# A decoder layer on one core: another order of the attention segments, four residual buffers, and the row maxima sent by ScalarE

### What is the reference?

```python
x = x + self_attention(layernorm(x), causal=True)        # Wq, Wk, Wv, Wo, bo
x = x + cross_attention(layernorm(x), ctx)               # Wq, bq, Wkv, bkv, Wo, bo
tokens = layernorm(x) * gamma + beta
top1 = argmax(tokens @ gate.T);  rank = place of the token in its expert's queue
h = gelu(einsum('ech,ehi->eci', dispatch, wi));  y = einsum('eci,eih->ech', h, wo)
out = x + prob(top1) * (rank < 512) * y[top1, rank]
```

### What was edited?

The segments run in the order self 0, 1, 2, cross 0, self 3, cross 1, 2, 3 in place of self 0, 1, cross 0, 1, self 2, 3, cross 2, 3; stacks, values and semaphores go by the parity of the place in that order (`PAR`, `TURN`) and not of the sequence. All fills of the next segment are put by one rule into steps 0 to 3 of the present one, those of the segment before into steps 2 and 3. The residual rows have four buffers, so all four sequences are loaded at the start; the value tiles are packed at 17 columns a head, with the 32 columns that a matmul reads overlapping the next head. The two transfers of a job's maxima are issued by ScalarE at slot 21, after that slot's exponential, and no longer by SyncE at slot 20.

```diff
-SEGMENTS = [(a, 2 * pair + p) for pair in range(B // 2) for a in range(2) for p in range(2)]
+SEGMENTS = [(0, 0), (0, 1), (0, 2), (1, 0), (0, 3), (1, 1), (1, 2), (1, 3)]
+PAR = {seg: n % 2 for n, seg in enumerate(SEGMENTS)}
+TURN = {seg: n // 2 for n, seg in enumerate(SEGMENTS)}
+VS, VW = HD + 1, H * (HD + 1) + HD
...
-AT_MAX, AT_MAX_MOVE = 19, 20
+AT_MAX, AT_MAX_MOVE, AT_MAX_SEND = 19, 20, 21
...
-    put(0, 6, ("lnx", 1))
-    put(0, 13, ("xT", 1), 2)
-    put(1, 6, ("qk", 1), 2)
-    put(2, 6, ("rT", 1), 2)
-    put(3, 6, ("v", 1), 2)
-    for s, (a, b) in enumerate(SEGMENTS):
+    for s in range(len(SEGMENTS) + 1):
         at = G * s
-        if a == 0:
-            put(at + 5, 12, ("kc", b), 2)
-            put(at + 6, 3, ("oT", b, 0), 1)
-            put(at + 6, 6, ("o", b, 0))
-            put(at + 6, 8, ("lny", b))
-            put(at + 7, 0, ("yT", b), 2)
-            put(at + 7, 6, ("qc", b), 2)
-            put(at + 7, 13, ("vc", b), 2)
-        else:
-            if b + 2 < B:
-                put(at + 4, 7, ("lnx", b + 2))
-                put(at + 4, 14, ("xT", b + 2), 2)
-                put(at + 5, 4, ("qk", b + 2), 2)
-                put(at + 5, 12, ("rT", b + 2), 2)
-                put(at + 6, 8, ("v", b + 2), 2)
-            put(at + 6, 11, ("oT", b, 1), 2)
-            put(at + 7, 0, ("o", b, 1), 5)
-            put(at + 7, 7, ("fin", b))
-            put(at + 8, 6, ("tT", b), 2)
-            put(at + 8, 10, ("logit", b))
-            put(at + 8, 13, ("rank", b))
+        if s + 1 < len(SEGMENTS):
+            a, b = SEGMENTS[s + 1]
+            if a == 0:
+                put(at, 4, ("lnx", b))
+                put(at, 11, ("xT", b), 2)
+                put(at, 16, ("qk", b), 3)
+                put(at + 2, 1, ("rT", b), 3)
+                put(at + 3, 2, ("v", b), 3)
+            else:
+                put(at, 2, ("lny", b))
+                put(at, 10, ("yT", b), 2)
+                put(at + 2, 1, ("qc", b), 3)
+                put(at + 2, 11, ("kc", b), 3)
+                put(at + 3, 5, ("vc", b), 3)
+        if s > 0:
+            a, b = SEGMENTS[s - 1]
+            put(at + 2, 4, ("oT", b, a), 2)
+            put(at + 2, 9, ("o", b, a), 3)
+            if a == 1:
+                put(at + 2, 14, ("fin", b))
+                put(at + 3, 8, ("tT", b), 2)
+                put(at + 3, 12, ("logit", b))
+                put(at + 3, 15, ("rank", b))
...
@@ sync
-                elif job_at(w[1], AT_MAX_MOVE):
-                    max_job(job_at(w[1], AT_MAX_MOVE))
...
@@ scalar
+            def max_job(j):
+
+                a, b, g = j
+                k = JOBS.index(j)
+                moved(act, ("max", j))
+                for part in range(2):
+                    act.dma_start(qst[PAR[a, b]][SROWS + part:SROWS + part + 1, GH * g:GH * g + GH, :].rearrange("p h (t c) -> p (h t) c", c=P),
+                                 mrow[16 * part:16 * part + 16, k % 2, :]).then_inc(d_max[PAR[a, b]][g], 16)
...
+                    if job_at(slot, AT_MAX_SEND):
+                        max_job(job_at(slot, AT_MAX_SEND))
```

More of the change, by code:

```diff
@@ L149, in __init__ @@
         self.ring, self.score, self.exp, self.split, self.norm, self.bias = {}, {}, {}, {}, {}, {}
+        self.norms = []
         for w in walk():
@@ L155, in __init__ @@
                         self.norm[f] = len(self.norm)
+                        self.norms.append(f)
                         if f[0] != "fin":
@@ L259, in build @@
             kst = [sba(f"kst{p}", [P, H, S], BF16) for p in range(2)]
-            V = [sba(f"v{p}", [P, T, H, 2 * HD]) for p in range(2)]
-            xb = [sba(f"xb{n}", [P, T, D]) for n in range(3)]
+            V = [sba(f"v{p}", [P, T, VW]) for p in range(2)]
+            xb = [sba(f"xb{n}", [P, T, D]) for n in range(B)]
             rot = sba("rot", [P, T, 2 * D])
@@ L281, in build, with v_rows @@
         x_lo = sb("x_lo", [P, 2, C, CAP], F32R)
+        def v_rows(p, t0, t1):
+            return V[p][:, t0:t1, 0:H * VS].rearrange("p t (h d) -> p t h d", d=VS)
         yg, rg = (k[:, :, :].rearrange("p h s -> p (h s)").bitcast(F32).rearrange("p (n d) -> p n d", n=B * T) for k in kst)
@@ L298, in build @@
         d_wqkv = sem("d_wqkv")
-        d_x = [sem(f"d_x{n}") for n in range(3)]
+        d_x = [sem(f"d_x{n}") for n in range(B)]
         c_ready, v_ready, z_ready = sem("c_ready"), sem("v_ready"), sem("z_ready")
@@ L315, in build @@
         pv_full, pv_moved = sem("pv_full"), sem("pv_moved")
-        res_ready, d_res = sem("res_ready"), two("d_res")
+        res_ready, d_res = sem("res_ready"), [sem(f"d_res{b}") for b in range(B)]
         tokg_ready, tok_ready = sem("tokg_ready"), sem("tok_ready")
@@ L382, in stack_full @@
         def stack_full(a, b):
-            return ((b // 2) * 2 + a + 1) * 16 * (1 + len(Q_PLACES))
+            return (TURN[a, b] + 1) * 16 * (1 + len(Q_PLACES))
         def max_rows_sent(j):
             a, b, g = j
-            return ((b // 2) * 2 + a) * 32 + 32
+            return TURN[a, b] * 32 + 32
         @block.sync
@@ L394, in stack_places @@
             def stack_places(f):
-                p = f[1] % 2
+                p = PAR[0 if f[0] == "rT" else 1, f[1]]
                 if f[0] == "rT":
@@ L427, in stack_part @@
                     sent.append((done, stack_full(a, f[1])))
[L429 to L436, removed]
             def load_rows(b):
-                sp.dma_start(xb[b % 3][:, :, :], x[b].rearrange("(t p) d -> p t d", p=P)).then_inc(d_x[b % 3], 16)
+                sp.dma_start(xb[b][:, :, :], x[b].rearrange("(t p) d -> p t d", p=P)).then_inc(d_x[b], 16)
             def load_ctx(b):
@@ L458, in fill @@
                     sp.wait_ge(res_ready, b + 1)
-                    sp.dma_start(resid[b].rearrange("(t p) d -> p t d", p=P), xn[b % 2][:, :, :]).then_inc(d_res[b % 2], 16)
-                    if b + 3 < B:
-                        load_rows(b + 3)
+                    sp.dma_start(resid[b].rearrange("(t p) d -> p t d", p=P), xn[cnt.norm[f] % 2][:, :, :]).then_inc(d_res[b], 16)
             load_rows(0)
@@ L479, in _ @@
                              tok[:, :, :]).then_inc(d_zero, 16)
+            load_rows(3)
             for w in walk():
@@ L529, in _ @@
             pool.memset(tok[:, :, :], 0.0).then_inc(z_ready, 1)
-            for v in V:
-                pool.memset(v[:, :, :, HD:2 * HD], 1.0).then_inc(v_ready, 1)
-            pool.wait_ge(v_ready, 2)
+            for p in range(2):
+                pool.memset(v_rows(p, 0, T)[:, :, :, HD:VS], 1.0).then_inc(v_ready, 1)
+                pool.memset(V[p][:, :, H * VS:VW], 1.0).then_inc(v_ready, 1)
+            pool.wait_ge(v_ready, 4)
             pool.memset(kst[0][SROWS:XROWS, :, :], 1.0).then_inc(v_ready, 1)
-            pool.wait_ge(v_ready, 3)
+            pool.wait_ge(v_ready, 5)
             pool.memset(kst[1][SROWS:XROWS, :, :], 1.0).then_inc(v_ready, 1)
-            pool.wait_ge(v_ready, 4)
+            pool.wait_ge(v_ready, 6)
             def add_bias(a, b):
@@ L543, in add_bias @@
                 for t in range(T):
-                    ins = pool.tensor_tensor(xb[b % 3][:, t, :], xb[b % 3][:, t, :], bo_sb[a], ALU.add)
+                    ins = pool.tensor_tensor(xb[b][:, t, :], xb[b][:, t, :], bo_sb[a], ALU.add)
                 ins.then_inc(bias_ready, 1)
@@ L568, in fill @@
                         pool.tensor_tensor(tok[:, t, :], tok[:, t, :], bet_sb, ALU.add).then_inc(tok_ready, 1)
-                    pool.tensor_tensor(xn[b % 2][:, :, :], xn[b % 2][:, :, :], xb[b % 3][:, :, :], ALU.add).then_inc(res_ready, 1)
+                    k = cnt.norm[f] % 2
+                    pool.tensor_tensor(xn[k][:, :, :], xn[k][:, :, :], xb[b][:, :, :], ALU.add).then_inc(res_ready, 1)
                 if kind == "rank":
@@ L644, in fill @@
                     name = f + (n,)
-                    move(name, V[b % 2][:, 2 * n:2 * n + 2, :, 0:HD], src=bank(name).rearrange("p (t h d) -> p t h d", t=2, h=H))
+                    move(name, v_rows(PAR[0, b], 2 * n, 2 * n + 2)[:, :, :, 0:HD], src=bank(name).rearrange("p (t h d) -> p t h d", t=2, h=H))
                 if kind in SPLIT_KINDS:
@@ L719, in score @@
                 a, b, g = j
-                p = b % 2
+                p = PAR[a, b]
                 hh, tiles = S_USES[a][n]
@@ L738, in score_T @@
                 kt, hh = divmod(m, GH)
-                h, p = GH * g + hh, b % 2
+                h, p = GH * g + hh, PAR[a, b]
                 n = cnt.exp[j, m]
                 if m == 0:
-                    pe.wait_ge(v_ready, 4)
+                    pe.wait_ge(v_ready, 6)
                     pe.wait_ge(d_max[p][g], max_rows_sent(j))
@@ L762, in values @@
                 q0 = kt * P if a == 0 else 0
-                mm = pe.matmul(pv_bank[32 * hh:32 * hh + 32, q0:S], V[b % 2][:, kt, GH * g + hh, :], prob[:, kt, hh, q0:S],
```

(32 more changed lines are left out.)

### Where does the old version spend its time?

The page is one execution under the profiler, slowest core; times in us unless marked ns, Lnnn a source line. Parts: engine busy times, 40 slices in busy tenths (PEclk is TensorE's granted clock), DMA queues, the critical chain, the costliest instruction groups (busy, mean ns, idle before and its releaser), DMA issues. The chain is left out here.

```text
span 947.1 us, 12585 instructions
## 1 busy us (share of the span) xinstructions
PE 713.0 (75%) x4360; PEld 398.7 (42%) x4361; DVE 604.8 (64%) x1484; ACT 398.1 (42%) x784; POOL 194.9 (21%) x161
## 2 busy tenths in 40 slices
PE   0849598978879868885797797969886267988950
PEld 0425344434233332443354443412333267977850
DVE  6358466667858639762877487747762446688662
ACT  0204354545544634452354455636554043364330
POOL 7513100200102202330211100200023422242235
PEclk9869989899989977997899999979978568999995
DMA  9570905054150531027005425180000153364357
GB/s 276 169 144 15 187 1 101 35 85 79 23 118 1 122 80 45 24 63 138 16 31 101 85 35 101 50 229 1 1 24 22 44 179 135 133 233 166 133 187 235
DMA packets 63576, 91.07 MB, mean 96 GB/s; under 512 B 6880, under 2 KB 54368, under 8 KB 60960
## 3 DMA queue, kind: packets, MB, share of 16 engines
q1 hardware_dynamic: 61984, 86.15, 35.9%
q0 software_dynamic: 1536, 4.20, 1.4%
HBM read 62.80 MB, written 27.26 MB: 95 GB/s over the span
## 5 line engine op out<-in xcount | busy, mean ns | idle before, releaser
L604 ACT ACTIVATE prob<-ps 128x512 f32<-128x512 f32 (+3 forms) x512 | 249.9, 518 | 290.1 <-PE ps L747 144.5
L1011 DVE TENSOR_REDUCE mx<-ps 128x1 f32<-128x512 f32 (+3 forms) x512 | 280.3, 582 | 138.8 <-PE ps L731 71.4
L747 PE MATMUL ps<-qst,kst 98*128 98x512 bf16 (+3 forms) x512 | 184.6, 368 | 53.4 <-issue 35.6
L728 PE MATMUL ps<-kst,qst 96*128 96x512 bf16 (+3 forms) x512 | 181.0, 368 | 44.6 <-DMA qst<-spill 18.7
L747 PEld LDWEIGHTS ps<-qst,kst 98*128 98x128 bf16 x512 | 50.8, 100 | 199.8 <-issue 102.0
L763 PE MATMUL ps<-prob,v 128*32 128x512 f32 (+3 forms) x1024 | 130.0, 583 | 5.5 <-ACT pv_sb L662 4.5
L728 PEld LDWEIGHTS ps<-kst,qst 96*128 96x128 bf16 x512 | 53.2, 104 | 88.8 <-DVE mx L1011 33.4
L559 POOL TENSOR_TENSOR parts<-rem,parts 128x512 bf16<-128x512 f32 x32 | 37.0, 1159 | 213.8 <-ACT parts L624 213.8
L351 POOL TENSOR_TENSOR w_lo<-w_raw,w_hi 128x1024 fp32r<-128x1024 f32 x18 | 43.8, 2448 | 121.7 <-ACT w_hi L629 121.7
L731 PE MATMUL ps<-cstb 128*128 128x128 bf16 x256 | 60.2, 237 | 0.0
L678 ACT ACTIVATE h_all<-ps 128x256 f32<-128x256 f32 (+1 forms) x64 | 28.0, 438 | 75.0 <-PE ps L880 74.9
(11 more groups left out here) (127 smaller groups left out, 1122.2 us busy)
## 6 DMA issues: line engine op xcount, KB each, us to landing
spill<-parts SPq DMA_DIRECT2D x32, 384.0 KB, 2.9
w_raw<-in_wi SPq DMA_DIRECT2D x10, 1024.0 KB, 6.6
w_raw<-in_wo_e SPq DMA_DIRECT2D x10, 1024.0 KB, 8.8
qst<-spill SPq DMA_DIRECT2D x16, 384.0 KB, 5.9
qst<-spill SPq DMA_DIRECT2D x48, 128.0 KB, 6.6
kst<-spill SPq DMA_DIRECT2D x16, 384.0 KB, 6.8
kst<-spill SPq DMA_DIRECT2D x48, 128.0 KB, 7.3
dsp<-disp SPq DMA_DIRECT2D x11, 512.0 KB, 6.4
```

The lines of the kernel that those rows point to most:

```text
L604: act.activation(prob[:, kt, h, q0:S], e_bank[n % N_E][:, q0:S], ACT.Exp, scale=SCALE).then_inc(e_done, 1)
L728: mm = pe.matmul(dst[:, o:o + w], qst[p][0:SROWS, h, qt * P:(qt + 1) * P], kst[p][0:SROWS, h, 0:w], start=True, stop=True)
L747: mm = pe.matmul(dst[:, q0:S], kst[p][0:XROWS, h, kt * P:(kt + 1) * P], qst[p][0:XROWS, h, q0:S], start=True, stop=True)
L1011: i = dve.tensor_reduce(mx[:, JOBS.index(j) % 2, hh, qt:qt + 1], s_bank[k % N_S][:, o:o + w], AX_X, ALU.max)
```

### How fast was the old version?

| what | value |
|---|---|
| median of 3 runs | 947.57 us (944.01 to 960.89) |
| the profiled execution | 948.89 us, span 947.1 us |
| TensorE (PE) busy | 713.0 us, 75% |
| VectorE (DVE) busy | 604.8 us, 64% |
| ScalarE (ACT) busy | 398.1 us, 42% |
| GpSimd (POOL) busy | 194.9 us, 21% |
| granted TensorE clock, mean | 0.879 |

### Did it help?

Faster: a run takes 3.2% less time than it did.

The changed kernel takes 919.88 us (915.24 to 920.51) against 952.62 us for the kernel before: ratio 0.9675, 95% interval 0.9577 to 0.9773. The profiled execution took 920.51 us, span 918.7 us, so the two traces differ by 28.4 us. The forecast was 890 us and its range ended at 918.

What follows compares the result with a forecast made beforehand. The prediction took attention to be bound by TensorE, busy 549.32 of 668.00 us, its idle time in a few long waits. Sum: 947.6 - 65 (stalls) - 12 (clock) + 13 (ScalarE) + 7 (stalls left) = 890 us, range 870 to 918.

Steps and rivals of the forecast that it cites:

- 65 us with 7 left: TensorE's attention waits for row maxima and cross segments' query stack: most of 65.2 us should go, some 7 us stay.
- about a third, 13 us: ScalarE's 64 issues at 587 ns, 38 us, delay exponentials; a third should reach TensorE through its two score buffers.
- the clock, 12 us forecast: Attention's granted clock, 0.90 overall and 0.58 after the longest stall: shorter stalls should give back some 12 us more.
- The strongest way to slower: ScalarE waits for VectorE's maxima copy, delaying exponentials 3 us in each of 32 jobs, 96 us: 980 us; slower, chance 0.04.

### Why was the prediction wrong?

**Main cause of the measured gain: TensorE no longer stalls for transfers into the query stack.** Those stalls were 65.2 us before, 46.5 for the row maxima (two small transfers a job) and 18.7 for the queries themselves, and 8.2 after, so 57.0 us went. For this both halves of the change are needed. With the new order, its fills and buffers, and the maxima still issued by SyncE the kernel took 935.9 us and waited 30.5 us for maxima and not at all for queries. With only the issue moved to ScalarE it took 927.8 us and waited 17.5 us for maxima and 20.3 for queries. Together it took 919.9, against 952.6 before. In time the moved issue is shown by itself (ratio 0.9731, 0.9664 to 0.9798); the 8 us that the order adds to it are within the intervals. This step of the forecast, 65 us with 7 left, was right in mechanism and in size. Of the 57 us, 31 came back as short waits for VectorE and ScalarE, and that VectorE's part of them was left out, with the clock's gain that was counted in, is what put the forecast of 890 us 30 us too low.

**ScalarE's issues cost what was forecast.** An issue holds ScalarE for 605 ns, 64 of them 39 us; "about a third, 13 us" was to reach TensorE. Waits for ScalarE rose by 13.2 us. With only the issue moved the waits for exponentials rose by 10.9, and with the new order alone, without ScalarE's issues, only from 4.5 to 6.7. No row stood behind the third, so that it came out this closely is luck in part.

**Failed step: the clock, 12 us forecast, no less busy time measured.** The step was that shorter stalls give TensorE its higher clock back, and that this shortens its work. The first half came true: in attention the mean granted clock rose from 0.90 to 0.92, and by the clock records of the two traces TensorE was busy at the lower level of 1.2 GHz for 88.0 us in place of 101.6. At 2.4 GHz the difference would be worth some 7 us, an estimate by half of 13.6. The second half did not: busy time for the same 3308 matmuls was 545.75 us before and 545.70 after, since at the full level it rose by 13.5 us, from 444.2 to 457.7, and not by 6.8. What took the other 7 us wasn't isolated. With only the issue moved the mean clock was 0.92 too and busy time 541.0 us; with the new order alone 556.4 us at 0.89, so the order by itself does cost clock. Where the fills went shows in single rows: products of the cross segments' queries that took 599 ns at the mean took 725 ns in the changed kernel.

```profile
L714 PE MATMUL ps<-xnT,xwq_sb 128*128 128x512 f32 x32 | 15.3, 599 | 0.0
```

```profile
L720 PE MATMUL ps<-xnT,xwq_sb 128*128 128x512 f32 x32 | 19.0, 725 | 0.0
```

**Failed step: VectorE's waits were left out of the sum.** The forecast took VectorE as an engine with time to spare, 443 of 668 us busy, and had no term for waits on it. They rose from 33.2 to 51.3 us, 18 us. They come with the order's fills: with the new order alone waits for the maxima that VectorE makes were 32.9 us, with only the issue moved 17.8. Shown is one part: the first projection of a segment stood one slot ahead of the job's normalisation, and VectorE waited for ScalarE's copy, 2.2 us in one case, while TensorE's transposition of the maxima waited behind it, 12.9 us in all. With that projection three slots later, and keys and values two and one, this wait vanished, 8.4 us of the waits for VectorE went in sum, and the kernel took 908.4 us (ratio to before 0.9525, against 0.9675 for the changed kernel). The other part, 30 us of waits for the maxima themselves, is only partly settled: taking half of the columns out of each maximum left 19.6 us and gave 900.6 us, and moving the norms left 23.7 us and gave nothing (919.3 us). So VectorE's load bears on it, and what remains of it wasn't isolated.

**The sum.** With 947.6 - 58 for the stalls + 13 for ScalarE + 18 for VectorE and no term for the clock one has 920.6, against 919.9 measured. That it fits within a microsecond is luck in part: the two profiled executions give 948.9 - 57.0 + 13.2 + 18.1 = 923.2 against 920.5, and the kernel before took 952.6 us by the median of all four runs. The strongest way to slower, ScalarE held up 3 us in each job by its wait for VectorE's copy, came only in a few jobs (for 0.8 us around 196 us in the changed kernel, and for 2.9 at the worst after the first job): TensorE's longest wait for an exponential was 2.0 us, and all of them 18.7.

**How short waits can cost more than their length.** In one stretch of the changed kernel, from 440 to 446 us, VectorE is busy 5.74 of 6 us with a norm between maxima, and the granted clock is 0.53, so mostly the lower level of 1.2 GHz. From 430 to 436 us, with TensorE busy for 5.02 of 6 us, it was the full 2.4 GHz. From 432 to 443 us TensorE waited for maxima five times, for 0.75 to 1.82 us. That these waits brought the clock down is inferred from this one stretch and not shown.

```profile
440.00:446.00 6.00, 4.50 (x23) 2.18 (x24) 5.74 (x16) 1.09 (x5) 1.76 (x3) 0.53 0.00 1
430.00:436.00 6.00, 5.02 (x36) 1.84 (x35) 5.58 (x27) 2.17 (x5) 2.51 (x3) 1.00 0.10 34
```

Halving VectorE's maxima in the kernel before agrees with it from the other side: 10.4 of the 13.4 us that attention gained were busy time of TensorE, without one matmul fewer, and the busy time at the lower level fell from 101.6 to 82.7 us.

**The issuing engine.** The worst landing of a maxima transfer was 9.9 us before and 9.8 with only the issue moved, though ScalarE's transfers then went through another queue, so the transfers still met the stacks' traffic and the queue isn't the cause. What went was the wait in SyncE's program behind spills and stacks: from VectorE's copy to the issue it took up to 10.1 us before, 8 us or more in three jobs, and at most 3.7 with the issue moved. Before, one pair of maxima was copied at 421.9 us and issued at 431.2, and the stall that followed was the longest. The Trainium skill, "DMA: Bandwidth & Descriptors", section "Issuing engines are not separate DMA queues", says that transfers from all engines run on the same 16 DMA engines and that issuing from several saves only the sequencer's time to initiate, usually small. The landings agree with its first half. On the second the measurement decides: moving 64 small transfers out of another program's order was worth 25 us here.

### What carries over to other kernels?

A small transfer that many jobs wait for should not stand in a program that also waits for large ones: move its issue, and count its issue time on the new engine. When fills are moved, look at what each in-order engine does in the next two slots: a copy that VectorE must wait for, one slot ahead of work that TensorE needs, cost some 11 us here. Look at the waits for the engine with time to spare too: 443 of 668 us busy did not keep VectorE from holding TensorE up for 18 us more. Take a clock gain from the rows of a kernel that was run, not from stalls that should go; a higher clock did not shorten the busy time here.

### What did the runs show of the hardware?

Waits of 0.75 to 1.8 us in a row, and not only stalls of 10 us, went with a fall of the granted clock from 1.00 (430 to 436 us) to 0.53 (440 to 446 us). A pair of small transfers issued by ScalarE held it for 1.15 us, and moving 64 transfers to it left their landing as it was, 1.8 us at the median and 9.8 against 9.9 at the worst. The experts' first product waited 8.9 us under "issue" in the changed kernel, 3.65 in the kernel before and 9.9 with only the maxima's issue moved; the cause wasn't tried, and what follows attention was only 2.2 us longer as a whole.
